# Mixing first behind the last tile, a last step in two parts with its sum on VectorE, and the spread of the weights' maxima moved

## The diff under test

Four things change. In body 10 SyncE stores and spreads the weights' maxima ahead of its load of tile 12, the first routed one, and no longer behind it; `SHARE` is 10 before and after. In bodies without a tile VectorE mixes a step before it makes the low half `gl` of the last tile. The last step is mixed in two parts, the first of which asks only for tile 102. The last step's output rows are loaded into `last` in mid course (behind the load of `ya` for step 8), VectorE adds the norm to them, and SyncE stores the sum plainly, in place of GpSimd's accumulating DMA.

```diff
@@ -1108,6 +1108,7 @@
               for n in range(2)]
         cmb = [sc(f"cmb{n}", [P, B, D]) for n in range(2)]
         lnc = [sc(f"lnc{n}", [P, B, D]) for n in range(2)]
+        last = sc("last", [P, B, D])
         stc = [sc(f"stc{n}", [P, B, 6]) for n in range(2)]
         mvc = [sc(f"mvc{n}", [P, B, 2]) for n in range(2)]
         vec = [sc(f"vec{n}", [P, B]) for n in range(2)]
@@ -1119,6 +1120,7 @@
                   " silu_ready gg_ready ggT_done gh_ready gl_ready y_done yo_ready tag_ready second_ready dest_ready").split()
         T = {n: sem("b_" + n) for n in namesB}
         xt_loaded = [sem(f"xt_loaded{n}") for n in range(2)]
+        last_loaded, last_ready, last_stored = sem("last_loaded"), sem("last_ready"), sem("last_stored")
         yt_stored = [sem(f"yt_stored{n}") for n in range(LANES)]
         namesC = "mix1 mix2 stat1 stats_ready vare rstd_ready shift_ready lnc_ready".split()
         U = {n: sem("c_" + n) for n in namesC}
@@ -1174,7 +1176,7 @@
                 eng.wait_ge(s_tab, 1)
             return bass.ds(entry(eng, 0, t, E), 1)
 
-        SHARE = 3 + NE - HEAD
+        SHARE = EARLY - 2
 
         def need_rows(eng, j):
 
@@ -1186,6 +1188,8 @@
                 need_dma(sp, xs_stored, s)
 
             def body(t):
+                if t.index == SHARE:
+                    share_largest(sp, spread_b, HEAD, NE)
                 if is_tile(t + 2):
                     u = t + 2
                     if is_routed(u):
@@ -1204,8 +1208,6 @@
                     need(sp, T["tag_ready"], 2 * (min(t.index + 1, T0) - EARLY))
                     width = DX if is_routed(u) else D
                     sp.dma_start(xt[t.side][:, 0:width], xs_d[bass.ds(row, P), 0:width]).then_inc(xt_loaded[t.side], 16)
-                if t.index == SHARE:
-                    share_largest(sp, spread_b, HEAD, NE)
                 c = step_at(t + 2)
                 if c:
                     if c.index == 0:
@@ -1214,9 +1216,15 @@
                     due(sp, U["mix2"], B, c + -2, B)
                     sp.dma_start(ya[c.side].rearrange("p b k d -> p b (k d)"), yt_by_step[c.index])\
                       .then_inc(ya_loaded[c.side], 16)
+                    if c.index == C // 2:
+                        need_dma(sp, x1_stored, C - 1)
+                        sp.dma_start(last[:, :, :], out_by_step[C - 1]).then_inc(last_loaded, 16)
             run_tiles(sp, body)
+            sp.wait_ge(last_ready, 1)
+            sp.dma_start(out_by_step[C - 1], last[:, :, :]).then_inc(last_stored, 16)
+            sp.wait_ge(last_stored, 16)
             for n in range(2):
-                sp.wait_ge(out_stored[n], 16 * C // 2)
+                sp.wait_ge(out_stored[n], 16 * ((C - n) // 2))
 
         def tensor_b(pe):
             mm = nc.tensor.matmul
@@ -1392,32 +1400,38 @@
             beside = [tiles_of_experts, expert_of_tiles, rows_of_tiles]
             beside += [lambda e=e: largest_of(e) for e in range(HEAD, NE)]
             beside += [lambda: None, lambda: scales(link, dve, spread_b, HEAD, NE)]
-            assert len(beside) == SHARE + 2
+            assert SHARE <= len(beside) - 2 <= SHARE + 1
 
             def mix(c, t):
 
                 due_dma(dve, ya_loaded, c)
-                due(dve, T["yo_ready"], 1, t + -3, 1)
                 due(dve, U["lnc_ready"], B, c + -2, B)
-                for b in range(B):
-                    V.scalar_tensor_tensor(cmb[c.side][:, b, :], ya[c.side][:, b, 0, :],
-                                           wts_all[:, bass.ds(c.index, 1), b, 0],
-                                           ysh[:, B * c.index + b, :],
-                                           ALU.mult, ALU.add).then_inc(U["mix1"], 1)
-                for b in range(B):
-                    due(dve, U["mix1"], B, c, b + 1)
-                    V.scalar_tensor_tensor(cmb[c.side][:, b, :], ya[c.side][:, b, 1, :],
-                                           wts_all[:, bass.ds(c.index, 1), b, 1],
-                                           cmb[c.side][:, b, :], ALU.mult, ALU.add).then_inc(U["mix2"], 1)
-                for b in range(B):
-                    due(dve, U["mix2"], B, c, b + 1)
-                    V.bn_stats(stc[c.side][:, b, :], cmb[c.side][:, b, :]).then_inc(U["stat1"], 1)
-                for b in range(B):
-                    due(dve, U["stat1"], B, c, b + 1)
-                    if b == 0:
-                        due(dve, U["shift_ready"], 1, c + -2, 1)
-                    settle(dve)
-                    V.bn_aggr(mvc[c.side][:, b, :], stc[c.side][:, b, :]).then_inc(U["stats_ready"], 1)
+                if c.index < C - 1:
+                    need(dve, T["yo_ready"], t.index - 2)
+                    stages = [range(B)]
+                else:
+                    stages = [[b] for b in range(B)]
+                for part in stages:
+                    if c.index == C - 1:
+                        need(dve, T["yo_ready"], NT - B + 1 + part[0])
+                    for b in part:
+                        V.scalar_tensor_tensor(cmb[c.side][:, b, :], ya[c.side][:, b, 0, :],
+                                               wts_all[:, bass.ds(c.index, 1), b, 0],
+                                               ysh[:, B * c.index + b, :], ALU.mult, ALU.add).then_inc(U["mix1"], 1)
+                    for b in part:
+                        due(dve, U["mix1"], B, c, b + 1)
+                        V.scalar_tensor_tensor(cmb[c.side][:, b, :], ya[c.side][:, b, 1, :],
+                                               wts_all[:, bass.ds(c.index, 1), b, 1],
+                                               cmb[c.side][:, b, :], ALU.mult, ALU.add).then_inc(U["mix2"], 1)
+                    for b in part:
+                        due(dve, U["mix2"], B, c, b + 1)
+                        V.bn_stats(stc[c.side][:, b, :], cmb[c.side][:, b, :]).then_inc(U["stat1"], 1)
+                    for b in part:
+                        due(dve, U["stat1"], B, c, b + 1)
+                        if b == 0:
+                            due(dve, U["shift_ready"], 1, c + -2, 1)
+                        settle(dve)
+                        V.bn_aggr(mvc[c.side][:, b, :], stc[c.side][:, b, :]).then_inc(U["stats_ready"], 1)
                 due(dve, U["stats_ready"], B, c, B)
                 due(dve, U["rstd_ready"], 1, c + -2, 1)
                 V.tensor_scalar(vec[c.side][:, :], mvc[c.side][:, :, 1], EPS, None, ALU.add).then_inc(U["vare"], 1)
@@ -1430,6 +1444,10 @@
                                        ALU.mult, ALU.mult).then_inc(U["shift_ready"], 1)
 
             def body(t):
+                if step_at(t) and not is_tile(t):
+                    if step_at(t + -1):
+                        shift(step_at(t + -1))
+                    mix(step_at(t), t)
                 if is_tile(t + -1):
                     u = t + -1
                     due(dve, T["gh_ready"], 1, u, 1)
@@ -1444,7 +1462,7 @@
                     V.tensor_tensor(xl[u.side][:, :, :].rearrange("p k t -> p (k t)"), pT[:, 0:D],
                                     xh[u.side][:, :, :].rearrange("p k t -> p (k t)"), ALU.subtract)\
                      .then_inc(T["xl_ready"], 1)
-                if step_at(t + -1):
+                if step_at(t + -1) and (is_tile(t) or not step_at(t)):
                     shift(step_at(t + -1))
                 if is_tile(t):
 
@@ -1454,8 +1472,13 @@
                     due(dve, T["ggT_done"], 1, t + -2, 1)
                     V.scalar_tensor_tensor(gg[t.side][:, :], sl[t.side][:, :], w_scale[:, 1, e], pH2[t.side][:, :],
                                            ALU.mult, ALU.mult).then_inc(T["gg_ready"], 1)
-                if step_at(t):
+                if step_at(t) and is_tile(t):
                     mix(step_at(t), t)
+                if step_at(t + -2) and step_at(t + -2).index == C - 1:
+                    due(dve, U["lnc_ready"], B, step_at(t + -2), B)
+                    dve.wait_ge(last_loaded, 16)
+                    V.tensor_tensor(last[:, :, :], lnc[(C - 1) % 2][:, :, :], last[:, :, :], ALU.add)\
+                     .then_inc(last_ready, 1)
                 if t.fixed and 0 <= t.index < len(beside):
                     beside[t.index]()
             run_tiles(dve, body)
@@ -1520,7 +1543,6 @@
                 rstd(Step.of(c))
                 if c > 0:
                     finish(Step.of(c - 1))
-            finish(Step.of(C - 1))
 
         phase_b.close()
```

## The computation

```python
def swiglu(x, w1, w2, w3):
    h = x @ w1
    return h * jax.nn.sigmoid(h) * (x @ w2) @ w3

def attn(x, Wq, Wk, Wv, Wo, Wg, bg):            # 16 heads of 16, a gated recurrence over the sequence
    ...
    def step(S, inp):
        q_t, k_t, v_t, g_t = inp
        S = g_t[:, :, None, None] * S + k_t[..., :, None] * v_t[..., None, :]
        y_t = jnp.einsum('bhi,bhij->bhj', q_t, S)
        return (S, y_t)
    ...
    return y @ Wo.T

def ffn(x, gate_w, ew1, ew2, ew3, sw1, sw2, sw3):   # 8 experts, 2 chosen for each token, one shared
    gate_out = x @ gate_w
    top_v, top_i = jax.lax.top_k(gate_out, 2)
    ...                                         # w: softmax over the two chosen, 0 elsewhere
    out = jax.vmap(one_expert, in_axes=(0, 0, 0, 2))(ew1, ew2, ew3, w).sum(0)   # swiglu(...) * w
    return out + swiglu(x, sw1, sw2, sw3)

x = L0_attn_x                                   # (2, 2048, 256) float32; H = 512
x = x + _layernorm(attn(_layernorm(x), ...))
x = x + _layernorm(ffn(_layernorm(x), ...))
```

## Where the time went without the edit

| | |
|---|---|
| time, median of 3 runs | 852.83 us (849.71 to 856.27) |
| the profiled execution's own time | 850.8 us |
| its span | 848.9 us |
| TensorE busy | 771.8 us, 91% |
| VectorE busy | 549.8 us, 65% |
| `spread_b<-largest_scratch`, 448 KB, from issue to landing | 3.9 us |
| `out_dram<-x`, plain store of 256 KB, from issue to landing | 2.2 us |
| `out_dram<-lnc`, accumulating store of 256 KB, from issue to landing, 815 us to the end | 4.2 to 5.2 us, median 4.4 us |
| 790 to 800 us: TensorE busy, DMA share, rate | 9.71 of 10 us, 0.97, 193 GB/s |
| granted clock, 340 to 350, 350 to 360, 360 to 370 us | 0.50, 0.82, 1.00 |
| granted clock, 829.6 to 832.4, 832.4 to 838.9, 838.9 to 842 us | 1.00, 0.70, 0.50 |

### Its profile

The page is one execution under the profiler, slowest core; times in us unless marked ns, Lnnn a source line. Parts: engine busy times, 40 slices in busy tenths (PEclk is TensorE's granted clock), DMA queues, the critical chain, the costliest instruction groups (busy, mean ns, idle before and its releaser), DMA issues.

```text
span 848.9 us, 25172 instructions
## 1 busy us (share of the span) xinstructions
PE 771.8 (91%) x8205; PEld 549.6 (65%) x8205; DVE 549.8 (65%) x1180; ACT 443.6 (52%) x955; POOL 485.2 (57%) x625
## 2 busy tenths in 40 slices
PE   5789888998999984699999999999999999999991
PEld 4567767787777763365666666666666666666661
DVE  4997988998998993599533333333333433459983
ACT  3655655666676642244555455555555555445652
POOL 4133334886776676675799996666663343303342
PEclk9999999999999997699999999999999999999996
DMA  7433333454345347792111112222222212238984
GB/s 248 110 82 78 95 95 83 130 152 116 115 136 155 101 139 237 235 330 78 51 32 29 33 29 78 86 77 83 83 71 63 65 57 59 63 83 187 185 184 57
DMA packets 61404, 92.70 MB, mean 109 GB/s; under 512 B 7776, under 2 KB 43744, under 8 KB 61280
## 3 DMA queue, kind: packets, MB, share of 16 engines
q1 hardware_dynamic: 43840, 59.48, 25.3%
q0 software_dynamic: 11264, 23.23, 10.4%
q10 hardware_dynamic: 6176, 8.40, 3.2%
HBM read 59.20 MB, written 31.87 MB: 107 GB/s over the span
## 4 chain that ended last, share of the span: by engine, by line
PE 53%; DMA 3%; DVE 3%; issue 1%; POOL 1%; ACT 0%; POOLq 0%; SPq 0%; DVEq 0%; ACTq 0%
PE bank L1243 30%; PE bank L1253 14%; PE bank L1234 5%; DMA xt<-xs_scratch 3%; PE bank L1228 3%; DVE cmb L1403 1%; DVE cmb L1409 0%; PE bank L767 0%; PE bank L747 0%; PE bank L757 0%; DVE gg L1455 0%; POOL rsc L1507 0%; POOL rs L553 0%; DVE state L914 0%; POOL x L593 0%
## 5 line engine op out<-in xcount | busy, mean ns | idle before, releaser
L1243 PE MATMUL bank<-W,xh 128*128 (+1 forms) x832 | 249.4, 381 | 3.4 <-DVE xl L1444 3.4
L1437 DVE TENSOR_TENSOR gl<-bank,gh 128x512 f16<-128x512 f32 x104 | 71.8, 690 | 156.6 <-ACT gh L1293 156.4
L1243 PE MATMUL bank<-W,xl 128*128 (+1 forms) x416 | 158.5, 381 | 0.0
L1253 PE MATMUL bank<-W,gh 128*128 (+1 forms) x832 | 141.9, 273 | 1.1 <-DVE gl L1437 1.1
L1501 POOL DMA_INDIRECT yt_scratch<-ysh,dest x72 | 77.3, 1073 | 103.3 <-ACT ysh L1326 70.6
L1326 ACT ACTIVATE ysh<-bank,w_scale 128x256 f32<-128x256 f32 x104 | 49.4, 475 | 149.3 <-PE bank L1253 149.3
L1455 DVE SCALAR_TENSOR_TENSOR gg<-sl,w_scale,bank 128x512 f32<-128x512 f32 x104 | 77.6, 746 | 70.5 <-ACT sl L1311 59.6
L1243 PEld LDWEIGHTS bank<-W,xh 128*128 128x128 f16 x832 | 81.2, 98 | 59.2 <-DVE xl L1444 5.4
L1253 PE MATMUL bank<-W,gl 128*128 (+1 forms) x416 | 113.4, 273 | 0.0
L574 POOL DMA_INDIRECT xs_scratch<-xn_all,posi x64 | 88.4, 1382 | 27.8 <-issue 13.6
L1253 PEld LDWEIGHTS bank<-W,gh 128*128 128x128 f16 x832 | 81.3, 98 | 32.5 <-ACT ysh L1326 1.3
(11 more groups left out here) (183 smaller groups left out, 1355.1 us busy)
## 6 DMA issues: line engine op xcount, KB each, us to landing
W<-gate_scratch SPq DMA_DIRECT2D x64, 256.0 KB, 4.9
xt<-xs_scratch SPq DMA_DIRECT2D x72, 130.0 KB
ysh<-yt_scratch SPq DMA_DIRECT2D x16, 512.0 KB, 4.2
W<-in_L_ffn_ew_dram ACTq DMA_DIRECT2D x15, 512.0 KB, 6.3
W<-in_L_ffn_ew_dram SPq DMA_DIRECT2D x9, 512.0 KB, 8.3
x_in<-in_L_attn_x_dram SPq DMA_DIRECT2D x16, 256.0 KB, 3.4
out_dram<-x SPq DMA_DIRECT2D x16, 256.0 KB, 2.2
xs_scratch<-xn_all SPq DMA_DIRECT2D x16, 256.0 KB, 3.3
```

Of the source, the lines that this page charges most:

```text
L1243: last = mm(dst[t.side][:, :], a[t.side][:, k, :], W16[:, e, m, s, k * H:(k + 1) * H], start=(n == 0), stop=(n == 3 * KC - 1))
L1253: last = mm(pYB[t.side][:, 0:D], a[t.side][:, c, :], W16[:, e, 2, s, c * D:(c + 1) * D], start=(n == 0), stop=(n == 3 * HC - 1))
L1437: V.tensor_tensor(gl[u.side][:, :, :].rearrange("p c t -> p (c t)"), pGT[:, :], gh[u.side][:, :, :].rearrange("p c t -> p (c t)"), ALU.sub ...
```

## On the chip

The kernel now needs 0.64% more time.

The changed kernel takes 854.85 us (median of 42 runs, 847.34 to 863.51), the kernel before 850.78 us (median of 42 runs, 842.74 to 856.47). The ratio is 1.0064, with a 95% interval of 1.0044 to 1.0084: 5.4 us slower, between 3.7 and 7.1 us. The ratios and intervals here are estimates from the fast runs alone, and the medians beside them are of all runs, so that the quotient of two medians can differ from the ratio: here the medians are 4.1 us apart. In the two executions that were profiled the difference is smaller, 850.8 against 848.9 us of span. By stages it is 0.4 us up to tile 11, 5.5 us from tile 11 to tile 13, 1.1 us won from there to tile 101's rows, and 2.9 us won behind them.

What follows compares the result with a forecast made beforehand. TensorE was taken to bound the kernel up to the last tile, then a serial chain over VectorE, GpSimd, ScalarE and a DMA. Sum: 852.8 - 3 + 3.7 + 1 + 1 = 855.5 us, range 851 to 860 us.

Steps and rivals of the forecast that it cites:

- The wait: At tile 12's transpose: its load, issued no sooner than 402.67 us behind 448 KB, leaves TensorE standing some 3.7 us.
- The half clock: Behind TensorE's stall for tile 12: it may bring half clock for some microseconds, 1 us more as a mean.
- The late load of 256 KB: Last step's rows, loaded among tile loads with DMA engines 0.97 busy: 1.3 us, about 1 us of it seen.
- the plain store: At the kernel's end: it takes 2.2 us after an add of 0.6 us and lands near 841.5 us.
- The gain at the end: Behind tile 101's rows: step 14 mixed first, last step half mixed early, sum stored plainly; 3 us won.
- the last variance: In the tail, for step 15: ready near 836.3 instead of 837.3 us, though the last tile comes 1.4 us later.

## Review

### Why the forecast had the direction right and the loss too small

The forecast was 2.7 us slower: 3 us won at the end, 3.7 us lost in a wait of TensorE for tile 12, 1 us lost to half clock behind it, and 1 us to a late load of 256 KB. It counted from the 852.8 us of three runs and gave 855.5 us. Measured were 854.85 us against 850.78 us, by the ratio 5.4 us slower, with an interval of 3.7 to 7.1 us. That the time itself came out within 0.7 us is in part luck: the start was 2.0 us too high and the loss too small.

**The main cause is the spread of the maxima, moved ahead of tile 12's load on SyncE.** With this move alone the kernel took 0.80% more (interval 0.43% to 1.16%), and from tile 11 to tile 13 it was 6.6 us longer, 5.5 us in the changed kernel; with the changed kernel's spread put back alone, the loss was gone (ratio 0.9986, interval 0.9955 to 1.0018).

- **The wait was right in size, by two errors that nearly cancel.** I read that tile 12's load would be issued no sooner than 402.67 us and land behind the spread's 448 KB, for a wait of 3.7 us, which puts the use at 405.4 us. The trace shows an issue at 403.58 us, use at 405.99 us and a wait of 3.73 us; with the move alone it is 3.85 us. So the load went out later than I had it (0.5 us, if one allows for the 0.4 us by which this execution ran behind) and then needed 2.4 us and not 2.7 us. And I gave the 448 KB on the queue too much weight. With the load put ahead of the spread, though still behind the maxima's store, TensorE waited 2.72 us all the same. Most of it comes from SyncE's issuing in order: it first waits for the last maximum (stored at 399.93 us), then 1.41 us for that store to land, then some 1.9 us between the spread's issue and the load's, in which it reads the tile's expert and row out of the table. No run takes these three apart. In the kernel before, this load stood behind neither the maxima's store nor the spread: it was issued at 393.43 us. The Trainium skill says of transfers on GpSimd's path ("DMA: Bandwidth & Descriptors", "Anatomy of one DMA — SWDGE (gpsimd) path") that DMA engines do not wait on semaphores: the issuing sequencer does, before dispatch. This trace agrees, for SyncE: a load whose data had long been ready was issued only after the 1.41 us wait for a landing that it has no use for. The trace has no duration of a single table read. In the kernel before, the stretch that holds the two reads for tile 13 is 1.36 us, from the end of the spread's issue to that tile's load; the rest of the 1.9 us may be the waits that the program has for tile 12 alone, which no run isolated.
- **The half clock was the step that failed: it was mis-sized.** I put it at 1 us, as the mean of a case that might not come. It came in all three traces with the wait, and cost 1.60 us (changed kernel), 2.58 us (the move alone) and 2.94 us (tile 12's load ahead of the spread). The granted clock fell to its half level in the course of waits of 3.73, 3.85 and 2.72 us and stayed there for 3.4, 6.8 and 6.8 us. So from tile 11 to tile 13 the stall cost 5.5, 6.6 and 5.8 us and not 4.7 us. The Trainium skill's "TensorE: Matmul & The Clock Gate" ("Terms") puts the penalty at about the throttled time times one minus the clock's share. By that, an estimate for half clock is 1.7 us for 3.4 us and 3.4 us for 6.8 us. The first agrees with the 1.60 us; the second is more than 2.58 and 2.94 us. In those two traces 1.6 and 0.8 us at half clock lay in the wait itself (a clock of 0.78 over 3.6 us, of 0.89 over 3.8 us), where TensorE had no work to slow down. The 5.3 and 6.0 us behind it, halved, give 2.6 and 3.0 us, which fits.
- **The late load of 256 KB was not resolved.** I charged 1 us. From 740 us on, TensorE's waits for tiles' loads sum to 1.3, 2.9, 2.6 and 2.9 us in the four kernels that have this load, and to 2.1, 1.9 and 2.4 us in the three without it: 0.3 us more in the mean, less than they scatter. The whole stretch from tile 13 to tile 101's rows is 420.8 to 424.1 us with the load and 421.2 to 421.9 us without, 0.8 us more in the mean and again less than the scatter. With this load and the plain store alone the kernel was not slower (ratio 0.9974, interval 0.9941 to 1.0007).
- **The gain at the end was right in size, with one part too large.** Forecast 3 us. From tile 101's rows to the end of the span the changed kernel is 2.9 us shorter, and 2.4 us with the spread put back. As forecast, step 14 is mixed at once and the last tile's low half comes later (TensorE waits 2.5 us for it, 1.1 us before), and the last variance is ready 8.1 us behind tile 101's rows, 9.2 us before. That 1.0 us is what I had forecast. But the plain store lands in 3.2 us (2.6 to 3.0 us in the three other kernels with it) and not in the 2.2 us of the first phase's stores. The accumulating store took 4.3 us. Up to the landing of the last store the gain is therefore 2.4 us, and the other 0.5 us lie between that landing and the end of the span, which I had not counted.

With the sizes that the traces show, the sum is 5.5 to 6.6 us for the spread, 0 to 1 us for the late load (not resolved) and 2.4 to 2.9 us won: 2.6 to 5.2 us slower, of which all from 3.7 us up lies inside the measured interval. The half clock explains 0.6 to 1.9 of the 2.7 us by which the loss exceeds the forecast. No further cause was located, and the interval is wide enough to need none.

Two things stay open. The gain of the end is seen in all five traces that have some part of it (1.3 to 2.9 us), but no run resolves it in time: each of the three kernels without the moved spread has a ratio below 1 and an interval that holds 1. And why the half clock lasted 3.4 us in one trace and 6.8 us in two was not found; no run isolated it from the wait that brings it on.

### What to carry to other kernels

On an engine that issues loads in order, each wait ahead of a load is put on the load's account: ask of a moved wait what stands behind it and how long before its use that was issued. Tile 12's load was issued at 393.43 us in the kernel before, some 6 us sooner than its use asked for, and at 403.58 us in the changed one. A wait of TensorE of some 3 to 4 us is then priced with the clock behind it, here 1.6 to 2.9 us more. And a gain of 3 us in a serial tail, well reasoned and real, is lost to one such stall in mid course.

### What was unexpected of the hardware

Half clock behind a single wait of TensorE did not have one length: 3.4 us behind a wait of 3.73 us, but 6.8 us behind waits of 3.85 and of 2.72 us. The shorter wait thus cost more after it (2.94 us) than the longer one (1.60 us). And plain stores of 256 KB to the same tensor landed in 2.2 us (median; 4.9 us at most) in the first phase of the kernel before, and in 2.6 to 3.2 us at the end, where an accumulating store of step 14 is under way beside them. That this store is what slows them was not tested.
